# A LoRA linear layer on eight cores: the first slice in 128 KB blocks from two queues, two row tiles at a time

### What does this kernel compute?

```python
def setup_inputs(seed=0):
    x            # (32, 128, 2048) f32: 32 sequences of 128 rows
    itok_B_6_15  # (32,) int32: the adapter of each sequence
    # base_weight (2048, 2048), base_bias (2048,), lora_A_w (32, 16, 2048), lora_B_w (32, 2048, 16), all f32

def reference(x, adapter_ids, base_weight, base_bias, lora_A_w, lora_B_w):
    result = jnp.einsum('bsd,od->bso', x, base_weight) + base_bias
    A = lora_A_w[adapter_ids]
    Bw = lora_B_w[adapter_ids]
    h = jnp.einsum('bsd,brd->bsr', x, A)
    result = result + jnp.einsum('bsr,bor->bso', h, Bw)
    return x + result
```

### Which lines change?

The first slice (k = 0) of X1 and of Y1 comes in two blocks of 128 KB each (256 of 512 columns) from a new input `quarters`. SyncE issues the two X blocks and ScalarE, as its first work, the two Y blocks. SyncE then issues slice 1, waits until the second X block has landed, and only then issues slices 2 and 3 and all that follows. ScalarE and VectorE convert block by block (X block 0, Y block 0, Y block 1, X block 1), and TensorE goes through slice 0 with two row tiles at a time.

Other parts move too. The first half of the second group's X is converted before the adapter columns of the first group (`x_high(1, 0, 2)` and `split_x(1, 0)` ahead of `a_high(0)` and `a_low(0)`), and the second group's adapter columns are converted after its first Y half. The four high-by-low matmuls of the last slice run ahead of the wait for the adapter columns. GpSimd computes the row numbers for the first gathers in one operation instead of two, and the others' after issuing them. VectorE's first clearing covers two elements instead of 256 on each partition.

```diff
--- before
+++ after
...
@@ -273,7 +279,7 @@
 
             def load_first(k):
                 for n, name in enumerate(("X1", "Y1")):
-                    sp.dma_start(raw[name][:, 0, k], first_slices[k, n]).then_inc(first_in[name, k], DMA)
+                    sp.dma_start(raw[name][:, 0, k], first_slices[k - 1, n]).then_inc(first_in[name, k], DMA)
 
             def store_last(c):
                 rows, b = slice(HALF - P, HALF), (RT + len(OUTS)) % STAGES
@@ -285,7 +291,11 @@
                 sp.dma_start(out[rows, j * HALF:(j + 1) * HALF], stage[:, o % STAGES]).then_inc(stage_out[o % STAGES], DMA)
 
             sp.dma_start(ids_sb[:], ids).then_inc(ids_in, DMA)
-            for k in range(GC):
+            for c in range(2):
+                sp.dma_start(raw["X1"][:, 0, 0, c * SUB:(c + 1) * SUB], quarters[0, c]).then_inc(x_quarter_in[c], DMA)
+            load_first(1)
+            sp.wait_ge(x_quarter_in[1], DMA)
+            for k in range(2, GC):
                 load_first(k)
 
             for h in range(2):
@@ -350,11 +360,12 @@
 
             gp.wait_ge(ids_in, DMA)
 
-            nc.gpsimd.tensor_tensor(rows_sb[:], ids_sb[:, 0], ids_sb[:, 1], ALU.mult).then_inc(rows_ready, 1)
+            nc.gpsimd.tensor_scalar(rows_sb[:, 0:TILES], ids_sb[:, 0, 0:TILES], float(P), ids_sb[:, 2, 0:1],
+                                    ALU.mult, ALU.add).then_inc(rows_ready, 1)
             gp.wait_ge(rows_ready, 1)
-            nc.gpsimd.tensor_tensor(rows_sb[:], rows_sb[:], ids_sb[:, 2], ALU.add).then_inc(rows_ready, 1)
-            gp.wait_ge(rows_ready, 2)
             gather_a(0)
+            nc.gpsimd.tensor_scalar(rows_sb[:, TILES:], ids_sb[:, 0, TILES:], ids_sb[:, 1, TILES:TILES + 1],
+                                    ids_sb[:, 2, TILES:TILES + 1], ALU.mult, ALU.add).then_inc(rows_ready, 1)
             nc.gpsimd.memset(eye_raw[:], 0.0).then_inc(eye_filled, 1)
             gp.wait_ge(eye_filled, 1)
             nc.gpsimd.affine_select(out=eye_raw[:], in_=eye_raw[:], compare_op=ALU.not_equal, fill=1.0, base=0,
@@ -363,6 +374,7 @@
             nc.gpsimd.tensor_copy(eye[:], eye_raw[:]).then_inc(eye_filled, 1)
             for name in ("X1", "Y1"):
                 gp.wait_ge(half_in[name, 1], DMA)
+            gp.wait_ge(rows_ready, 2)
             gather_b(0)
             gather_a(1)
             gather_b(1)
@@ -414,13 +426,16 @@
 
                     act.wait_ge(unit_done, RT * (g - 1))
                 for x_h in x_halves(g, h):
-                    wait_operand(product, "X", q, x_h)
-                    x_high(g, 2 * x_h, 2)
-                if h == 0 and product in H_PRODUCTS:
+                    if (g, x_h) != (1, 0):
+                        wait_operand(product, "X", q, x_h)
+                        x_high(g, 2 * x_h, 2)
+                if h == 0 and g != 1 and product in H_PRODUCTS:
                     a_high(g)
                 for w_h in w_halves(g, h):
                     wait_operand(product, "Y", q, w_h)
                     w_high(g, 2 * w_h, 2)
+                if h == 0 and g == 1:
+                    a_high(g)
 
             def keep_p1(r):
                 act.wait_ge(unit_done, RT * group_of("P1", 1) + r + 1)
@@ -453,13 +468,32 @@
 
                 nc.scalar.activation(b_stack[:], b_raw[:], COPY, scale=mask_sb[:, 0:1]).then_inc(b_hi_done, 1)
 
-            act.wait_ge(warm_cleared, 1)
+            for c in range(2):
+                act.dma_start(raw["Y1"][:, 0, 0, c * SUB:(c + 1) * SUB], quarters[1, c]).then_inc(w_quarter_in[c], DMA)
+            act.wait_ge(probe_cleared, 1)
             nc.scalar.activation(act_probe[:], h_stack[0:1, 0, 0:2].bitcast(f32), COPY)
-            for k in range(GC):
+            def x_quarter_high(c):
+                n = slice(c * SUB, (c + 1) * SUB)
+                act.wait_ge(x_quarter_in[c], DMA)
+                nc.scalar.activation(x_hi[:, 0, 0, n], raw["X1"][:, 0, 0, n],
+                                     COPY).then_inc((x_quarter_hi, x_hi_done)[c], 1)
+
+            def w_quarter_high(c):
+                act.wait_ge(w_quarter_in[c], DMA)
+                nc.scalar.activation(w_hi[:, 0, 0, c, AC:AC + SUB], raw["Y1"][:, 0, 0, c * SUB:(c + 1) * SUB],
+                                     COPY).then_inc((w_quarter_hi, w_hi_done)[c], 1)
+
+            x_quarter_high(0)
+            w_quarter_high(0)
+            w_quarter_high(1)
+            x_quarter_high(1)
+            for k in range(1, GC):
                 act.wait_ge(first_in["X1", k], DMA)
                 x_high(0, k, 1)
                 act.wait_ge(first_in["Y1", k], DMA)
                 w_high(0, k, 1)
+            act.wait_ge(half_in["X1", 0], DMA)
+            x_high(1, 0, 2)
             a_high(0)
             for n in range(UNITS + 2):
                 s, u = divmod(n, RT)
@@ -599,18 +633,35 @@
                                             ALU.add).then_inc(staged, 1)
 
 
-            nc.vector.memset(h_stack[:, 0:2].bitcast(f32), 0.0).then_inc(warm_cleared, 1)
+            nc.vector.memset(h_stack[0:1, 0, 0:2].bitcast(f32), 0.0).then_inc(probe_cleared, 1)
             nc.vector.memset(h_cols[:].bitcast(f32), 0.0).then_inc(cols_cleared, 1)
 
             dve.wait_ge(cols_cleared, 1)
             for s in range(2):
                 ones = slice(P // 2 + s * AC + RANK, P // 2 + s * AC + RANK + 2)
                 nc.vector.memset(h_cols[:, s, ones].bitcast(f32), 1.0).then_inc(cols_cleared, 1)
-            for k in range(GC):
+            def x_quarter_low(c):
+                n = slice(c * SUB, (c + 1) * SUB)
+                dve.wait_ge((x_quarter_hi, x_hi_done)[c], 1)
+                nc.vector.tensor_tensor(x_lo[:, 0, 0, n], raw["X1"][:, 0, 0, n], x_hi[:, 0, 0, n],
+                                        ALU.subtract).then_inc((x_quarter_lo, x_lo_done)[c], 1)
+
+            def w_quarter_low(c):
+                n = slice(c * SUB, (c + 1) * SUB)
+                dve.wait_ge((w_quarter_hi, w_hi_done)[c], 1)
+                nc.vector.tensor_tensor(w_lo[:, 0, 0, n], raw["Y1"][:, 0, 0, n], w_hi[:, 0, 0, c, AC:AC + SUB],
+                                        ALU.subtract).then_inc((w_quarter_lo, w_lo_done)[c], 1)
+
+            x_quarter_low(0)
+            w_quarter_low(0)
+            w_quarter_low(1)
+            x_quarter_low(1)
+            for k in range(1, GC):
                 dve.wait_ge(x_hi_done, k + 1)
                 x_low(0, k, 1)
                 dve.wait_ge(w_hi_done, k + 1)
                 w_low(0, k, 1)
+            split_x(1, 0)
             a_low(0)
             for n in range(UNITS + 2):
                 s, u = divmod(n, RT)
@@ -636,14 +687,16 @@
                 if s + 1 < GROUPS and u < 3:
                     if split_part(s, u) is not None:
                         for h in x_halves(s + 1, split_part(s, u)):
-                            split_x(s + 1, h)
+                            if (s + 1, h) != (1, 0):
+                                split_x(s + 1, h)
                     if ended(n, "P2", "P4") == 0:
 
                         h_split(product_of(n), 0)
                     if (s, u) in DIAG_IN:
                         add_diag(DIAG_IN[s, u])
 
-                    if u == (1 if s == group_of("P2", 1) else 0) and PRODUCTS[(s + 1) // GROUPS_OF] in H_PRODUCTS:
+                    a_unit = 1 if s in (0, group_of("P2", 1)) else 0
+                    if u == a_unit and PRODUCTS[(s + 1) // GROUPS_OF] in H_PRODUCTS:
                         a_low(s + 1)
                     if u != 1:
                         for h in w_halves(s + 1, u // 2):
@@ -771,7 +824,22 @@
 
             def first_group():
 
-                for k in range(GC):
+                for x_part in range(2):
+                    pair = (2 * x_part, 2 * x_part + 1)
+                    pe.wait_ge((x_quarter_hi, x_hi_done)[x_part], 1)
+                    for c in range(2):
+                        pe.wait_ge((w_quarter_hi, w_hi_done)[c], 1)
+                        for r in pair:
+                            plain(r, 0, c, "hh")
+                    for c in range(2):
+                        pe.wait_ge((w_quarter_lo, w_lo_done)[c], 1)
+                        for r in pair:
+                            plain(r, 0, c, "hl")
+                    pe.wait_ge((x_quarter_lo, x_lo_done)[x_part], 1)
+                    for c in range(2):
+                        for r in pair:
+                            plain(r, 0, c, "lh")
+                for k in range(1, GC):
                     halves_now = (0, 1) if k < GC - 1 else (1,)
                     for part, high, done in (("hh", x_hi_done, w_hi_done), ("lh", x_lo_done, None),
                                              ("hl", w_lo_done, None)):
@@ -781,9 +849,12 @@
                         for side in halves_now:
                             for r in range(RT):
                                 plain(r, k, (r // 2 + side) % 2, part)
+                for r in range(RT):
+                    high_low(0, r, GC - 1, r // 2)
```

(23 more changed lines are left out.)

### What does the profiler show before the change?

One profiled execution on the slowest core, in us unless ns is written; L12 is line 12 of the kernel. 1 busy time (PEld: TensorE's weight loads), 2 busy tenths in 40 slices (PEclk: granted clock), 3 DMA queues, 4 the chain that ended last, 5 costly groups with the idle time before them and its releaser, 6 DMA issues.

```text
span 180.4 us, 3265 instructions; the slowest of 8 cores (178.7 to 180.4 us)
## 1 busy us (share of the span) xinstructions
PE 169.4 (94%) x1137; PEld 157.6 (87%) x1137; DVE 134.0 (74%) x190; ACT 76.6 (42%) x110; POOL 20.2 (11%) x25
## 2 busy tenths in 40 slices
PE   0199999999999999999999999999999999999994
PEld 0199999999999999999999998888888888889883
DVE  1354945365969999999999894899999699993131
ACT  3444752357324691593805315728070350730000
POOL 1830274000040000002400000000140000000000
PEclk9999999999999999999999999999999999999999
DMA  4989999999999548900402997000040011431113
GB/s 67 267 288 341 341 329 301 299 332 335 349 356 330 219 145 203 385 25 0 116 4 76 265 300 294 0 0 0 2 120 0 0 58 58 182 113 57 58 60 116
DMA packets 8095, 30.63 MB, mean 170 GB/s; under 512 B 1296, under 2 KB 1552, under 8 KB 5776
## 3 DMA queue, kind: packets, MB, share of 16 engines
q1 hardware_dynamic: 7056, 27.29, 46.6%
q0 software_dynamic: 1024, 3.15, 6.0%
HBM read 26.23 MB, written 4.19 MB: 169 GB/s over the span
## 4 chain that ended last, share of the span: by engine, by line
PE 88%; DVE 3%; DMA 3%; issue 2%; ACT 1%; SPq 0%; DVEq 0%; ACTq 0%
PE acc L673 14%; PE acc L685 14%; PE acc L677 13%; PE acc L705 11%; PE acc L707 11%; PE acc L706 11%; PE acc L760 7%; DMA raw_Y<-first_slices 3%; PE acc L700 1%; PE acc L697 1%; PE acc L698 1%; PE acc L723 1%; PE acc L726 1%; PE acc L769 1%; DVE raw_X L523 1%
## 5 line engine op out<-in xcount | busy, mean ns | idle before, releaser
L673 PE MATMUL acc<-w_hi,x_hi 128*128 128x288 f32 (+1 forms) x228 | 66.3, 291 | 0.0
L685 PE MATMUL acc<-w_hi,x_lo 128*128 128x272 f32 (+1 forms) x228 | 64.8, 284 | 0.0
L677 PE MATMUL acc<-w_lo,x_hi 128*128 128x256 f32 x228 | 63.9, 280 | 0.0
L391 ACT ACTIVATE x_hi<-raw_X 128x1024 fp32r<-128x1024 f32 (+1 forms) x30 | 29.9, 1000 | 45.3 <-PE acc L707 25.0
L486 DVE TENSOR_TENSOR x_lo<-raw_X,x_hi 128x1024 fp32r<-128x1024 f32 (+1 forms) x30 | 34.3, 1151 | 15.5 <-ACT x_hi L391 15.4
L673 PEld LDWEIGHTS acc<-w_hi,x_hi 128*128 128x128 f32 x228 | 43.0, 189 | 0.0
L677 PEld LDWEIGHTS acc<-w_lo,x_hi 128*128 128x128 f32 x228 | 42.9, 188 | 0.0
L685 PEld LDWEIGHTS acc<-w_hi,x_lo 128*128 128x128 f32 x228 | 42.9, 188 | 0.0
L491 DVE TENSOR_TENSOR w_lo<-raw_Y,w_hi 128x1024 fp32r<-128x1024 f32 (+1 forms) x30 | 34.4, 1151 | 9.2 <-ACT w_hi L395 9.2
L705 PE MATMUL acc<-w_hi,x_hi 128*128 128x512 f32 x88 | 34.7, 394 | 0.0
L707 PE MATMUL acc<-w_hi,x_lo 128*128 128x512 f32 x88 | 34.5, 392 | 0.0
(11 more groups left out here) (56 smaller groups left out, 124.4 us busy)
## 6 DMA issues: line engine op xcount, KB each, us to landing
raw_X<-xT SPq DMA_DIRECT2D x10, 1024.0 KB, 22.3
raw_Y<-wT SPq DMA_DIRECT2D x8, 1024.0 KB, 17.6
out<-stage SPq DMA_DIRECT2D x15, 256.0 KB, 2.3
raw_X<-first_slices SPq DMA_DIRECT2D x4, 256.0 KB, 6.6
raw_Y<-first_slices SPq DMA_DIRECT2D x4, 256.0 KB, 6.9
raw_X<-second_halves SPq DMA_DIRECT2D x2, 512.0 KB, 11.3
raw_Y<-second_halves SPq DMA_DIRECT2D x2, 512.0 KB, 12.2
out<-stage SPq DMA_DIRECT2D x2, 128.0 KB, 1.7
```

The lines of the kernel that those rows point to most:

```text
L391: nc.scalar.activation(x_hi[:, g % 2, k:k + n], what, COPY).then_inc(x_hi_done, 1)
L673: nc.tensor.matmul(acc[:, 2 * r + c, n], x_hi[:, g % 2, k, r * P:(r + 1) * P], w_hi[:, g % 2, k, c, n], start=first, stop=False, skip_grou ...
L677: nc.tensor.matmul(acc[:, 2 * r + c, AC:AC + SUB], x_hi[:, g % 2, k, r * P:(r + 1) * P], w_lo[:, g % 2, k, c * SUB:(c + 1) * SUB], start=F ...
L685: return nc.tensor.matmul(acc[:, 2 * r + c, n], x_lo[:, g % 2, k, r * P:(r + 1) * P], w_hi[:, g % 2, k, c, n], start=False, stop=last, ski ...
```

### How long did it take before?

| What | Before |
|---|---|
| time, median of 3 runs (lowest to highest) | 182.93 us (182.07 to 183.13) |
| profiled execution, its own time | 181.92 us |
| its span, slowest core (all cores) | 180.4 us (178.7 to 180.4) |
| PE busy | 169.4 us, 94% |
| PEld (weight loads) busy | 157.6 us, 87% |
| DVE busy | 134.0 us, 74% |
| ACT busy | 76.6 us, 42% |
| POOL busy | 20.2 us, 11% |
| HBM read, written | 26.23 MB, 4.19 MB |

### What did the forecast say?

TensorE was taken to bound the kernel, so only the opening could give time back. Starting 2 to 3 us earlier, less waiting for the adapter columns, saves 1.5 to 1.8 us: 181.2 us, range 179.2 to 183.0.

### What happened to the run time?

Run time went up by 2.7%.

With the change the kernel took 187.31 us (median of 4 runs, 187.20 to 188.08) against 182.65 us before (4 runs): 1.0266 times as long, with a 95% interval of 1.0222 to 1.0309. It became slower.

What follows compares the result with a forecast made beforehand.

Steps and rivals of the forecast that it cites:

- what the pause costs: At the first group's adapter columns: columns ready near 19.3 us, TensorE done with everything else near 18 us and waiting there.
- early start: At the opening: two 128 KB blocks and half-size conversions let TensorE begin at about 5 to 6.2 us, 2 to 3 earlier.
- the sentence on the other side: SyncE's wait delays later loads by 2 us, TensorE runs dry, perhaps at its slow rate: 184.5 us; slower had chance 0.09.
- old point: Start of the adapter columns' stage before, 20.39 us, plus 0.5 us for four matmuls moved ahead of the wait: 20.9 us.
- the landing of the X half: Second group's first X half, converted before the first group's adapter columns: if landing near 16.5 us, columns ready near 19.3 us.
- The slow first stretch: Slice 0's 24 matmuls, 0.21 us each, lasting until 13.28 us: TensorE starts slow, and an earlier start moves this forward.

### Why the prediction missed

The forecast was 181.2 us (179.2 to 183.0), with 0.45 for faster and 0.09 for slower; the kernel took 187.31 us.

- **The main cause.** ScalarE and VectorE convert the second group's first X half ahead of the first group's adapter columns, and SyncE's new wait (for the second X block, ahead of its issue of slice 2 and all that follows) delays that half's landing to 17 to 18.7 us. TensorE, which starts earlier than before, comes to the adapter columns, pauses on all eight cores for 0.9 to 2.2 us, and 1 to 4 us after it has gone on the granted clock falls to 0.50, the lower of its two levels (1.2 GHz of 2.4). On the slowest core it stayed there for 10 us, which cost an estimated 5.0 us, while the later columns cost 1.6 us; on average over the cores it was 3.4 us and 0.8 us. With the adapter columns put first again the kernel took 1.009 times the time of before (1.002 to 1.017), without SyncE's wait 1.010 times (0.998 to 1.022), without both 1.000 times (0.995 to 1.005), against 1.0266 (1.022 to 1.031) with both. With 16 matmuls of zeros put into the pause it took 1.0105 times (0.999 to 1.022), though TensorE came to the columns' stage at nearly the same time (median of the cores 20.8 us against 20.9 us). The clock follows the time: a mean of 0.991 or less was seen on 29 of 32 cores with the whole change, on 9 of 48 with the columns first, 4 of 16 without the wait, 7 of 24 with the pause filled, 5 of 56 without both, and on 1 of 232 of the kernel before.

- **The step that failed: what the pause costs.** The prediction saw the pause: columns ready near 19.3 us, TensorE done near 18 us. It counted it at its own length, as a part of an early start that does not reach the end. That the clock falls behind it stood only in the sentence on the other side ("perhaps falls back to its slow rate", 184.5 us), at 9%. The core whose rows the prediction used, core 1, shows the step by itself: its columns' stage did begin 0.8 us earlier than its old point (20.05 us against 20.9 us), but 6.8 us at clock 0.50 then cost about 3.4 us, and its span grew from 180.4 to 182.7 us. The trace of before held a warning: its first 24 matmuls took 5.06 us after an idle opening, 0.21 us each, and eight later ones 1.11 us together.

- **The second step that failed: the landing of the X half.** The second group's first X half was put "near 16.5 us as before", although the same prediction named SyncE's wait as a risk. On core 3 slice 2 was issued at 6.42 us instead of 3.39 us, and the conversion of the half began at 18.13 us. Without the wait it began at 15.4 to 16.2 us over the cores, earlier even than the forecast said. With the real landing the same chain on core 3 (conversion 1.06 us, subtraction 1.23 us, columns 0.5 us) gives 20.9 us; TensorE went on at 21.07 us.

- **The early start was mis-sized.** Forecast: 5 to 6.2 us, as the first two 128 KB blocks are together as many bytes as the X slice before. Measured: 4.99 to 7.14 us over the cores, 6.70 us on the slowest, against 6.97 to 8.22 us before. Over the cores the conversion of the first X block began at 4.1 to 6.3 us, that of the whole 256 KB X slice of before at 4.7 to 5.8 us: half the bytes did not land in half the time. The Trainium skill, "Perfetto Trace Analysis", section "DMA Optimizations", says that splitting transfers into smaller chunks may allow some to start sooner. Here the trace agrees for the earliest cores (4.1 us against 4.7 us) and not for the latest (6.3 us against 5.8 us).

- **What held.** The slow first stretch moves with the start (5.13 us for slice 0 on core 3, 5.06 us on the slowest core before), and the adapter columns did stop TensorE. The prediction's case for a slower kernel named SyncE's wait and the slow rate; it missed that the wait alone is harmless. Put into the kernel before, the wait cost nothing (ratio 0.999, 0.997 to 1.002), and the new order of conversions 0.3% (1.003, 1.000 to 1.007). They cost together, with a TensorE that starts earlier.

- **What stays open.** Why 0.9% were left with the adapter columns first: the clock still fell on some core in every execution, but behind which wait is seen only in one longer execution (185.35 us) that the ratio does not hold. There TensorE was dry for 3.2 us at the third group's weights on one core. Without SyncE's wait as well, one longer execution (187.00 us) shows the same on six cores, for 2.3 to 4.0 us, so SyncE's wait is not needed for it. That fits loads that are late for an earlier TensorE, but it was not isolated. It also stays open what the early start is worth by itself: without both suspects the three executions in which no core's clock fell took 181.86 to 182.04 us against a median of 182.81 us before. And it stays open what beside the pause's length lowers the clock: with the pause filled two cores of eight fell all the same, and in one execution of the kernel before with the new order alone two pauses of 1.0 us lowered none.

### What carries over to other kernels?

Where an engine starts earlier, ask of each later wait which transfer ends it, and whether that transfer has moved too: here one step made TensorE earlier, another made a load later, a third put a needed small conversion behind that load, and the last two, tried alone in the kernel before, cost nothing and 0.3%. Keep small work that the busiest engine needs now ahead of big work that it needs later, above all where the big work waits for a DMA. And do not count a pause of TensorE by its length alone: look at the granted clock behind it, for here a pause of 1.5 us was followed by a loss of another 5 us (an estimate from 10 us at half clock).

### What did the runs show of the hardware?

In the changed kernel pauses of 0.9 to 2.2 us for the adapter columns were followed on all eight cores, 1 to 4 us after work had resumed, by 3 to 10 us at a granted clock of 0.50 while TensorE had work all the time. That a short pause can cost several times its length had not been expected. The Trainium skill, "TensorE: Matmul & The Clock Gate", section "HAM oscillation — how this bites in real kernels", describes a kernel whose waits for DMA throttle TensorE so that the work behind them starts cold. This case's trace agrees in the loss, 1.49 us of pause and then clock 0.50 from 22 to 32 us on core 3, and differs in the start: here the first matmuls behind the pause, from 21.07 us, still ran at full clock.

With 16 matmuls that only add zeros put into the pause, the clock stayed at 1.00 on six of eight cores. And not every pause lowers it: in the kernel before, core 6 paused 0.7 us for the same columns and kept a mean clock of 1.000.
